# A macaron block with attention: float32 projections, GpSimd normalising both row sets, VectorE's side work spread over a step's turns

## The chip, the cores and the metric

One NeuronCore of a Trainium2 chip runs the whole program in one launch. The metric is device time in microseconds; lower is better. A kernel's time is the median of its runs on the device. In the profile PE is TensorE, DVE VectorE, ACT ScalarE, POOL GpSimd and SP SyncE; all are in-order queues that wait for each other through semaphores.

## The reference

The input is x, 16 sequences of 256 tokens of 128 features, in float32. The block adds half a mixture-of-experts feed-forward (8 experts, the best 2 of a softmax gate), then causal attention with 16 heads of 8 features, then again half the same feed-forward, each on a layer-normalised x:

```python
def heads(W):
    return (x @ W).reshape(B, S, NUM_HEADS, D_K).transpose(0, 2, 1, 3)
Q, K, V = (heads(WQ), heads(WK), heads(WV))
score = jnp.einsum('bhqd,bhkd->bhqk', Q, K) / jnp.sqrt(jnp.asarray(D_K, x.dtype))
score = score + mask
score = score - jnp.max(score, axis=-1, keepdims=True)
score = jnp.exp(score)
score = score / jnp.sum(score, axis=-1, keepdims=True)
out = jnp.einsum('bhqk,bhkd->bhqd', score, V)
return out.transpose(0, 2, 1, 3).reshape(B, S, E) @ WO

x = x + 0.5 * ffn(layernorm(x))
x = x + attention(layernorm(x))
x = x + 0.5 * ffn(layernorm(x))
```

## The kernel before

x stays in SBUF as 32 tiles of 128 tokens (`X`); four tiles make a group, so there are 8 groups, and a group holds two sequences. The order of work on every engine is written out by hand: each engine has its own function for each stage, and the engines meet at semaphores. Products that need more than float16 precision are made of split inputs: a high float16 part and a low one, hence three matmuls (`split_product`) where one would do.

The program runs in three stretches. The first feed-forward ends at about 215 us of the profile. The attention follows, to about 476 us, as 16 steps (`step`), one for each sequence b. The second feed-forward ends the program. Side work of the stages beside it is woven into the attention's steps: the last rows of the first feed-forward (gathered by POOL, added to x by `add` on DVE), and the routing for the second.

A step has eight turns (u on PE and ACT, k on DVE, slot on POOL), one for each pair of heads. In a turn PE makes the scores of a later sequence (`score_products`, `score_masks`, four turns ahead of the step), then the transposed scores of this one (`score_t_products`, `score_t_masks`), and then what else the turn has. DVE takes the row maxima of the first (`row_max`, L1310), ACT the exponential of the second (`exp`, L941). The scores have one buffer: the next `score_products` waits for the last `row_max` (`s_reduced`), and a `row_max` waits for its scores (`s_ready`).

What else there is in a turn matters here:

- `o_back` on PE in turns 1 and 3 transposes the finished sequence's output back (L1838), and `o_norm` on DVE in the same turns (RECIPROCAL L1324, then L1326) divides it by its sum. `o_transpose` (turn 5), ACT's `o_high` and DVE's `o_low` split it again, and `o_project` (turn 7) multiplies it by WO; `x_add` on DVE ends the step.
- In an even step (q even) the layer norm of group G+2 for the attention's own input: DVE's `ln_stat` (turn 0) and `ln_mean_of` (turn 1), POOL's `layer_norm` (a power of -1/2), DVE's `normalise` (turn 4, four tiles, L1043), PE's `x_transpose`, ACT's `x_high` and DVE's `x_low`. `project` makes Q and K in turns 1 and 3 of the next, odd step, and V in turn 3 of the even step after; it stands ahead of `o_back` in PE's queue. `q_high`, `k_high` (ACT) and `q_low`, `k_low` (DVE, turns 2 and 4) split Q and K.
- In an odd step from b = 3 on the routing of a finished group (`route`): DVE's `row_stats` and `row_means` in turn 0, POOL's `route_norm`, DVE's `normalise_rows` in turns 2 and 3 (L1068), ACT's `rows_high`, DVE's `rows_low` (turn 5), PE's `transpose_rows` (5 and 6), ACT's `transposed` (6), PE's `gate` and DVE's `logits` (7).
- POOL also clamps the combined maxima (`clamp`, slot 3, after DVE's `combine_max`); PE's `max_transpose` in turn 4 waits for it, ahead of `values`, the product with V. In steps 0 to 7 POOL issues four gathers a step, in steps 11 to 15 up to seven scatters.

```python
for k in range(PAIRS):                     # DVE, step
    ahead = score_bank(b, q, k)
    if ahead is not None:
        row_max(*ahead)
...
            dve.wait_ge(m1_freed, m1_use(b - 1) + 5)
            row_stats(route, buf, range(TILES))
            row_means(1, route, buf)
```

Of the kernel before, what the change touches and what calls it, by code (L numbers as in the profile page):

```python
# [101 lines left out]
def build_macaron(nc, x_in, w_up1, w_up3, w_down, w_small, out, batches):  # L102
# [8 lines left out]
    with ctx:  # L111
# [38 lines left out]
        xh = sb("xh", [P, 2, GTOK], F16)  # L150
        xl = sb("xl", [P, 2, GTOK], F16)
# [43 lines left out]
        oh = sb("oh", [P, SEQ], F16)  # L195
        ol = sb("ol", [P, SEQ], F16)
# [111 lines left out]
        oh_done = sem("oh_done")  # L308
        ol_done = sem("ol_done")
# [275 lines left out]
        def _(pool):  # L585
# [50 lines left out]

            def route_norm(s, g, buf):
# [66 lines left out]
            for d, (s, t, k) in enumerate(GATHERS[0]):  # L704
                pool.wait_ge(y_ready, done(gather_unit(0, d), D_HID))
                gather(s, t, [k])
                if d in (14, 20):
                    layer_norm(d // 20)

# [7 lines left out]
            def step(b, q, G, scores=True, ln=True, gathers=(), route=None, scatters=(None, ())):  # L717
                first, moments = scatters
                for slot in range(PAIRS):
                    if slot == 3 and scores:  # L720
                        clamp(b + 1, q + 1)
                    if slot == 2 and q % 2 == 0 and ln:
                        layer_norm(G + 2)
# [19 lines left out]
            route_norm(1, GROUPS - 1, GROUPS % 2)  # L743
            assert sent == 2 * RT[2]
# [9 lines left out]
        def _(act):  # L754
# [11 lines left out]
            s_.activation(wsh[:, :], wsmall_f[:, :], ACT.Copy, scale=WSCALE).then_inc(w_hi, 1)  # L766

            def x_high(use, par):
                act.wait_ge(m0_ready, done(use))
                s_.activation(xh[:, par, :], bank[:, B_M0, :], ACT.Copy).then_inc(m0_hi, 1)  # L770
# [130 lines left out]
            def q_high(G, par):  # L901
                act.wait_ge(m0_ready, done(m0_use(G, 1)))
                s_.activation(qksplit[:, par, 1, :], bank[:, B_M0, :], ACT.Copy, scale=1.0 / WSCALE)\
                    .then_inc(m0_hi, 1)

            def k_high(G, par):
                act.wait_ge(m0_ready, done(m0_use(G, 2)))
                s_.activation(qksplit[:, par, 2, :], bank[:, B_M0, :], ACT.Copy, scale=1.0 / WSCALE)\
                    .then_inc(m0_hi, 1)

            def v_copy(G, par):
# [3 lines left out]
                             ACT.Copy, scale=1.0 / WSCALE).then_inc(m0_freed, 1)  # L915
# [15 lines left out]
            def o_high(use):  # L931
                act.wait_ge(m1_ready, done(use))
                s_.activation(oh[:, :], bank[:, B_M1, 0:SEQ], ACT.Copy).then_inc(oh_done, 1)

            def step(b, q, G, prev=True, route=None):
                for u in range(PAIRS):
# [6 lines left out]
                    if u == 0 and prev:  # L943
                        o_copy(b - 1, q - 1, 1)
                    if q % 2 == 1 and G_ok(G + 2):
# [15 lines left out]
                    if u == 5:  # L961
                        if prev:
                            o_high(m1_use(b) + 3)
                        o_copy(b, q, 0)
                    if q % 2 == 0 and u == 5 and G_ok(G + 2):
                        x_high(m0_use(G + 2), (q // 2) % 2)
                    if u == 6 and route is not None:
                        transposed(route)

            def first_groups(slot):  # L970
                first = NT[1] - 6
                if slot == first:
                    x_high(m0_use(0), 0)
# [7 lines left out]
                if slot == first + 4:  # L981
                    x_high(m0_use(1), 1)
# [10 lines left out]
            for b in range(batches):  # L993
                step(b, b % 4, b // 2, prev=b > 0, route=b // 2 - 1 if b % 2 and b > 1 else None)
# [13 lines left out]
            for i in range(LAG):  # L1008
                ahead(U_SECOND + i, U_SECOND, U_END)
                if i == 0:  # L1010
                    o_high(M1_TAIL + 2)
# [6 lines left out]
        def _(dve):  # L1018
# [8 lines left out]
            v_.scalar_tensor_tensor(wsl[:, :], wsmall_f[:, :], WSCALE, wsh[:, :], ALU.mult, ALU.subtract)\  # L1027
                .then_inc(w_lo, 1)
# [7 lines left out]
            def ln_mean_of(n, t):  # L1036
                hold(dve, ln_stats, TILES * n + t + 1)
                v_.bn_aggr(meanvar[:, t, :], stats[:, t, :]).then_inc(ln_mean, 1)

            def normalise(n, t, tile):  # L1040
                if t == 0:
                    dve.wait_ge(rstd_done, done(n))
                v_.tensor_scalar(xn[:, t, :], x_tile(tile), meanvar[:, t, 0:1], rstd[:, t:t + 1],  # L1043
                                 ALU.subtract, ALU.mult).then_inc(xn_done, 1)

            def x_low(n_hi, use, par):
                dve.wait_ge(m0_hi, done(n_hi))
                v_.tensor_tensor(xl[:, par, :], bank[:, B_M0, :], xh[:, par, :], ALU.subtract)\
                    .then_inc(m0_freed, 1)


            def hi_use(g):
                return 3 * g
# [5 lines left out]
            def row_means(s, g, buf):  # L1059
                for t in range(TILES):  # L1060
# [3 lines left out]
            def normalise_rows(g, buf, tiles=range(TILES)):  # L1064
                dve.wait_ge(r_rstd_done, done(GROUPS + g))
                dve.wait_ge(xs_lo, GROUPS + g)
                for t in tiles:
                    v_.tensor_scalar(r_xn[:, g % 2, t, :], x_tile(TILES * g + t),  # L1068
                                     r_meanvar[:, buf, t, 0:1], r_rstd[:, buf, t:t + 1], ALU.subtract, ALU.mult)\
                        .then_inc(r_xn_done, 1)  # L1070
# [226 lines left out]
            def q_low(G, par):  # L1297
                dve.wait_ge(m0_hi, done(3 * G + 1))
                v_.scalar_tensor_tensor(qksplit[:, par, 0, :], bank[:, B_M0, :], 1.0 / WSCALE,
# [681 lines left out]
```

## Time and profile before

| | |
|---|---|
| median of 3 runs | 650.75 us (644.14 to 651.97) |
| profiled execution: device time | 648.96 us |
| its span, first to last instruction | 647.2 us |
| busy in the span: PE / DVE / ACT / POOL | 77% / 71% / 59% / 42% |
| granted TensorE clock, mean | 0.963 of full speed |

The device time of the profiled execution is 1.8 us more than its span; what is worked out from the rows is set against it. Times in the rows are microseconds from the span's start. In a timeline's row the first number is the start, the second the length of the merged instructions; in brackets stands how long the engine was idle ahead of it, and what ended that. In a grouped row the two numbers behind the bar are busy time in us and the mean ns of one.

### The profile page before, as it was taken

To read this page: it belongs to the slowest core of one execution; us is meant where nothing else is said; L and a number is where in the kernel's file an instruction comes from. 1 tells how busy PE (TensorE), PEld (TensorE's weight loads), DVE (VectorE), ACT (ScalarE), POOL (GpSimd) and SP (SyncE) were. 2 spreads that over 40 slices of the span, in tenths; PEclk is the share of its full clock that TensorE was granted. 3 is DMA by queue.
4 is the path that set the end of the run, shared out by engine and by line. 5 is a ranking of instruction groups with operands and counts; after the bars stand their busy time and mean duration, and the time that the engine had idled before them with its cause. 6 is when DMAs were issued, how large, how long until landed. Compare 5 with 4: busy or idle time off the path is not lost.

```text
span 647.2 us, 21068 instructions
## 1 busy us (share of the span) xinstructions
PE 498.2 (77%) x7950; PEld 390.5 (60%) x7950; DVE 460.2 (71%) x1089; ACT 382.3 (59%) x723; POOL 270.3 (42%) x322
## 2 busy tenths in 40 slices
PE   1329778899877577887888986777677889888994
PEld 1327657678766345555555664555356679677783
DVE  5646864465575877898989899766357566477887
ACT  5956545566555155665766665655565467467665
POOL 7464355650654032333432110454515530566662
PEclk9999889999898868999999999998999899999998
DMA  9981943635853321374422020210034455643232
GB/s 271 310 273 37 284 81 95 136 107 124 164 116 107 106 66 44 109 208 133 137 62 73 27 84 3 93 53 31 35 75 119 115 115 132 135 113 94 67 82 54
DMA packets 124992, 72.29 MB, mean 112 GB/s; under 512 B 51936, under 2 KB 118752, under 8 KB 124896
## 3 DMA queue, kind: packets, MB, share of 16 engines
q1 hardware_dynamic: 117984, 56.78, 33.0%
q0 software_dynamic: 6912, 14.17, 8.1%
q8 instruction: 67, 1.10, 0.8%
q14 instruction: 29, 0.24, 0.1%
HBM read 18.88 MB, written 34.87 MB: 83 GB/s over the span
## 4 chain that ended last, share of the span: by engine, by line
PE 24%; DVE 23%; issue 6%; ACT 4%; another core or an unknown queue 2%; DVEq 1%; DMA 1%; POOL 0%; ACTq 0%; POOLq 0%
DVE negmax L1310 10%; PE bank L1520 4%; PE bank L1518 3%; PE bank L1519 3%; DVE pt L1185 2%; PE bank L1761 2%; PE bank L1659 2%; DVE X L1202 2%; ACT pt L941 1%; PE bank L1651 1%; PE bank L1653 1%; PE bank L1838 1%; PE bank L1791 1%; PE bank L1823 1%
## 5 line engine op out<-in xcount | busy, mean ns | idle before, releaser
L691 POOL DMA_INDIRECT yg<-sorted_y,row x108 | 110.4, 1022 | 142.8 <-PE bank L1800 51.8
L1193 DVE SCALAR_TENSOR_TENSOR pt<-bank,pt 128x512 f32<-128x512 f32 x122 | 84.2, 691 | 106.4 <-PE bank L1520 54.4
L941 ACT ACTIVATE pt<-bank 128x768 f32<-128x768 f32 x128 | 103.8, 811 | 87.2 <-PE bank L1800 82.3
L677 POOL DMA_INDIRECT sorted_x<-xs,row x108 | 113.1, 1047 | 96.9 <-ACT pt L829 36.0
L1310 DVE TENSOR_REDUCE negmax<-bank 128x6 f32<-128x768 f32 x128 | 121.4, 951 | 27.0 <-PE bank L1778 23.5
L823 ACT ACTIVATE pt<-bank 128x512 f32<-128x512 f32 x122 | 72.9, 598 | 37.3 <-PE bank L1520 30.6
L1651 PE MATMUL bank<-w2h,pt 128*128 (+1 forms) x488 | 73.4, 221 | 14.0 <-ACT pt L829 10.9
L1185 DVE TENSOR_TENSOR pt<-pt 128x512 f16<-128x512 f32 x122 | 83.4, 683 | 0.3 <-ACT pt L829 0.3
L1761 PE MATMUL bank<-zc 63*64 63x128 f16 (+1 forms) x1024 | 48.0, 264 | 40.6 <-DVE negmax L1310 33.4
L829 ACT ACTIVATE pt<-pt 128x512 f16<-128x512 f32 x122 | 76.8, 630 | 2.0 <-DVE pt L1193 1.5
L1653 PE MATMUL bank<-w2l,pt 128*128 (+1 forms) x488 | 72.3, 221 | 2.3 <-issue 2.1
L836 ACT ACTIVATE yb<-bank 128x256 f32<-128x256 f32 x82 | 31.4, 383 | 57.8 <-PE bank L1659 26.9
L1761 PEld LDWEIGHTS bank<-zc 63*64 63x64 f16 x1024 | 19.4, 108 | 70.8 <-DVE negmax L1310 52.4
L1651 PEld LDWEIGHTS bank<-w2h,pt 128*128 128x128 f16 x488 | 48.3, 99 | 22.5 <-issue 20.1
L1659 PE MATMUL bank<-w2h,pt 128*128 (+1 forms) x488 | 49.2, 223 | 13.3 <-DVE pt L1185 7.9
L1518 PE MATMUL bank<-pt,w1h 128*128 128x256 f16 x164 | 46.7, 285 | 10.5 <-DVE logit L1080 7.1
L1791 PE MATMUL bank<-zc 64*64 64x256 f16 (+1 forms) x1024 | 50.0, 249 | 4.5 <-ACT pt L941 4.1
L1653 PEld LDWEIGHTS bank<-w2l,pt 128*128 128x128 f16 x488 | 48.1, 99 | 5.4 <-issue 2.4
L1519 PE MATMUL bank<-pt,w1h 128*128 128x256 f16 x164 | 46.7, 285 | 0.3 <-issue 0.3
L1520 PE MATMUL bank<-pt,w1l 128*128 128x256 f16 x164 | 46.6, 284 | 0.0
L1518 PE MATMUL bank<-pt,w3h 128*128 128x256 f16 x164 | 46.2, 282 | 0.0
L1520 PE MATMUL bank<-pt,w3l 128*128 128x256 f16 x164 | 46.0, 280 | 0.2 <-issue 0.2
(181 smaller groups left out, 1304.3 us busy)
## 6 DMA issues: line engine op xcount, KB each, us to landing
sorted_y<-yb SPq DMA_DIRECT2D x82, 128.0 KB
zc<-qk_rows SPq DMA_DIRECT2D x96, 64.0 KB
sorted_x<-zeros SPq DMA_DIRECT2D x2, 2944.0 KB, 14.1
qk_rows<-qksplit SPq DMA_DIRECT2D x8, 512.0 KB
sorted_x<-zeros SPq DMA_DIRECT2D x1, 2432.0 KB, 11.5
sorted_x<-zeros SPq DMA_DIRECT2D x1, 2176.0 KB, 10.3
X<-x_in SPq DMA_DIRECT2D x8, 256.0 KB, 5.5
zc<-w_up SPq DMA_DIRECT2D x8, 256.0 KB, 6.8
```

The lines of the kernel that those rows point to most:

```text
L677: ps.indirect_dma_start(out=sorted_x[s], out_offset=bass.IndirectOffsetOnAxis(ap=row[:, s, k, t:t + 1], axis=0), in_=xs[:, R0[s] + t, :], ...
L691: ps.indirect_dma_start(out=yg[:, a % D_YG, k, :], out_offset=None, in_=sorted_y[s], in_offset=bass.IndirectOffsetOnAxis(ap=row[:, s, k, t ...
L829: s_.activation(hidh[:, n % D_HID], prod[:, n % D_H], ACT.Copy).then_inc(hi_done, 1)
L941: s_.activation(pt[:, hg, (u % 2) * 768:(u % 2 + 1) * 768].rearrange("p (a n) -> p a n", a=2), bank[:, B_ST:B_ST + 2, 0:384], ACT.Exp, sca ...
L1185: v_.tensor_tensor(hidl[:, q], prod[:, n % D_H], hidh[:, q], ALU.subtract)\
L1193: v_.scalar_tensor_tensor(prod[:, n % D_H], bank[:, B_H3 + n % 2, :], 1.0 / WSCALE, silu[:, n % D_H], ALU.mult, ALU.mult).then_inc(prod_do ...
L1310: v_.tensor_reduce(negmax[:, q % 2, k], bank[:, b0:b0 + 2, 0:384].rearrange("p a (s k) -> p a s k", k=P), AX.X, ALU.max, negate=True).then ...
L1518: t_.matmul(dst, ah, bh, start=True, stop=False)
L1520: return t_.matmul(dst, al, bh, start=False, stop=True)
L1651: t_.matmul(dst[u], hidh[:, q, toks[u][c]], w2h[:, cols], start=u + c == 0, stop=False, skip_group_check=True)
L1653: t_.matmul(dst[u], hidh[:, q, toks[u][c]], w2l[:, cols], start=False, stop=False, skip_group_check=True)
L1761: t_.matmul(bank[side(g), b0 + a, qb * P:(qb + 1) * P + qb * P], zc[rows, par, 0, u, q0 + HALF * g:q0 + HALF * (g + 1)], zc[rows, par, 1, ...
```

## The change

Q, K, V and the output projection multiply float32 by float32 in one matmul each instead of three float16 ones; the low parts `xl` and `ol` and the DVE instructions that make them go, and ACT's copies write float32 (`xt`, `ob`) and free the bank themselves. The four normalising instructions of a group move from DVE to POOL in both places. `row_means` moves from turn 0 to turn 1 of an odd step, behind `o_norm`; the attention's statistics are spread over turns 0, 1 and 2 of an even step; `rows_low` moves from turn 5 to 6; the additions of gathered rows move from turns 5 and 7 to 4 and 6 in even steps, and each step now takes one that was its predecessor's. The gate of a route (`transposed`, `gate`, `logits`) moves from the odd step's turns 6 and 7 into turns 0 to 2 of the next even one, and `x_transpose` from turn 5 to 6.

```diff
+            def normalise_rows(g, buf):
+                pool.wait_ge(r_rstd_done, done(GROUPS + g))
+                pool.wait_ge(xs_lo, GROUPS + g - 1)
+                for t in range(TILES):
+                    ps.tensor_scalar(r_xn[:, g % 2, t, :], X[:, (TILES * g + t) * D:(TILES * g + t + 1) * D],
+                                     r_meanvar[:, buf, t, 0:1], r_rstd[:, buf, t:t + 1], ALU.subtract, ALU.mult)\
+                        .then_inc(r_xn_done, 1)
...
                     if slot == 1 and route is not None:
                         route_norm(1, *route)
+                        normalise_rows(*route)
...
-            s_.activation(wsh[:, :], wsmall_f[:, :], ACT.Copy, scale=WSCALE).then_inc(w_hi, 1)
+            s_.activation(wsh[:, 4 * D:NSMALL], wsmall_f[:, 4 * D:NSMALL], ACT.Copy, scale=WSCALE).then_inc(w_hi, 1)
...
-                    last = split_product(bank[:, B_M0, :], wsh[:, w], wsl[:, w], xh[:, par, :], xl[:, par, :])
+                    last = t_.matmul(bank[:, B_M0, :], wsmall_f[:, w], xt[:, par, :], start=True, stop=True)
...
-                        last = split_product(bank[:, B_M0, toks], xh[:, par, toks], xl[:, par, toks],
-                                             wsh[:, WV], wsl[:, WV])
+                        last = t_.matmul(bank[:, B_M0, toks], xt[:, par, toks], wsmall_f[:, WV], start=True, stop=True)
...
-                    last = split_product(bank[:, B_M1, toks], oh[:, toks], ol[:, toks], wsh[:, WO], wsl[:, WO])
+                    last = t_.matmul(bank[:, B_M1, toks], ob[:, toks], wsmall_f[:, WO], start=True, stop=True)
...
-                    if prev and k == 6:
-                        o_low(b)
...
-                            row_means(1, route, buf)
-                        if k == 2:
-                            normalise_rows(route, buf, range(2))
-                        if k == 3:
-                            normalise_rows(route, buf, range(2, TILES))
-                        if k == 5:
-                            rows_low(1, route)
+                        if k == 1:
+                            row_means(1, route, buf)
+                        if k == (5 if last else 6):
+                            rows_low(1, route)
```

VectorE in the first turns of an odd step (step 5), before; L1057 and L1062 are `row_stats` and `row_means`, L1299 is `q_low`, L1068 `normalise_rows`:

```order
L1057 BN_STATS r_stats<-X 128x6 x4
L1062 BN_AGGR r_meanvar<-r_stats 128x2 x4
L1310 TENSOR_REDUCE negmax<-bank 128x6
L1324 RECIPROCAL rden<-bank 128x16
L1326 TENSOR_TENSOR on<-bank,rden 128x128
L1310 TENSOR_REDUCE negmax<-bank 128x6
L1299 SCALAR_TENSOR_TENSOR qksplit<-bank,qksplit 128x512
L1068 TENSOR_SCALAR r_xn<-X,r_meanvar,r_rstd 128x128 x2
L1310 TENSOR_REDUCE negmax<-bank 128x6
```

and the same place in the changed kernel:

```order
L1063 BN_STATS r_stats<-X 128x6 x4
L1310 TENSOR_REDUCE negmax<-bank 128x6
L1324 RECIPROCAL rden<-bank 128x16
L1326 TENSOR_TENSOR on<-bank,rden 128x128
L1070 BN_AGGR r_meanvar<-r_stats 128x2 x4
L1310 TENSOR_REDUCE negmax<-bank 128x6
L1299 TENSOR_TENSOR qksplit<-bank,qksplit 128x512
L1310 TENSOR_REDUCE negmax<-bank 128x6
```

The four aggregations now stand between `o_norm` and the next row maximum, and the two normalising instructions ahead of the third one are gone.

GpSimd in the same step, before; L691 is a gather, L640 and L646 are `route_norm`, L713 is `clamp`:

```order
L691 DMA yg<-sorted_y,row 128x128 x4
L640 TENSOR_SCALAR r_var_eps<-r_meanvar 128x4
L646 TENSOR_TENSOR r_rstd<-r_var_eps,minus_half 128x4
L713 TENSOR_SCALAR negmax_h<-negmax 128x32
L691 DMA yg<-sorted_y,row 128x128 x4
```

and in the changed kernel, where L653 and L659 are `route_norm`, L646 is `normalise_rows` and L727 is `clamp`:

```order
L704 DMA yg<-sorted_y,row 128x128 x4
L653 TENSOR_SCALAR r_var_eps<-r_meanvar 128x4
L659 TENSOR_TENSOR r_rstd<-r_var_eps,minus_half 128x4
L646 TENSOR_SCALAR r_xn<-X,r_meanvar,r_rstd 128x128 x4
L727 TENSOR_SCALAR negmax_h<-negmax 128x32
L704 DMA yg<-sorted_y,row 128x128 x4
```

Four instructions over 128x128 have come in ahead of the clamp for which PE waits.

VectorE in turns 3 to 7 of the even step before it (step 4), before; L1043 is `normalise`, L1202 an addition, L1332 `o_low`, L1048 `x_low`, L1336 `x_add`:

```order
L1326 TENSOR_TENSOR on<-bank,rden 128x128
L1310 TENSOR_REDUCE negmax<-bank 128x6
L1043 TENSOR_SCALAR xn<-X,meanvar,rstd 128x128 x4
L1310 TENSOR_REDUCE negmax<-bank 128x6
L1202 SCALAR_TENSOR_TENSOR X<-yg,weight,X 128x128 x2
L1310 TENSOR_REDUCE negmax<-bank 128x6
L1332 TENSOR_TENSOR ol<-bank,oh 128x256
L1048 TENSOR_TENSOR xl<-bank,xh 128x512
L1310 TENSOR_REDUCE negmax<-bank 128x6
L1202 SCALAR_TENSOR_TENSOR X<-yg,weight,X 128x128 x2
L1336 SCALAR_TENSOR_TENSOR X<-bank,X 128x256
```

and in the changed kernel, where L1332 is `x_add`:

```order
L1326 TENSOR_TENSOR on<-bank,rden 128x128
L1310 TENSOR_REDUCE negmax<-bank 128x6
L1202 SCALAR_TENSOR_TENSOR X<-yg,weight,X 128x128 x2
L1310 TENSOR_REDUCE negmax<-bank 128x6 x2
L1202 SCALAR_TENSOR_TENSOR X<-yg,weight,X 128x128 x2
L1310 TENSOR_REDUCE negmax<-bank 128x6
L1332 TENSOR_TENSOR X<-bank,X 128x256
```

Normalising, `o_low` and `x_low` have left; one turn has nothing beside its row maximum.

## Rows read from the trace of the kernel before

**Rows 1.** Groups by line and shape, whole span: the VectorE instructions that leave

```profile
L1068 DVE TENSOR_SCALAR r_xn<-X,r_meanvar,r_rstd 128x128 f32<-128x128 f32 x32 | 9.5, 358 | 0.0
...
L1043 DVE TENSOR_SCALAR xn<-X,meanvar,rstd 128x128 f32<-128x128 f32 x32 | 9.1, 356 | 0.3 <-POOL rstd L635 0.3
...
L1332 DVE TENSOR_TENSOR ol<-bank,oh 128x256 f16<-128x256 f32 x16 | 6.7, 416 | 3.9 <-ACT oh L933 3.9
...
L1048 DVE TENSOR_TENSOR xl<-bank,xh 128x512 f16<-128x512 f32 x8 | 5.5, 682 | 0.0
```

**Rows 2.** Timeline of VectorE, step 4 (even)

```profile
292.70 0.95 DVE L1310 TENSOR_REDUCE negmax<-bank 128x6 f32<-128x768 f32 x1
...
297.70 0.96 DVE L1310 TENSOR_REDUCE negmax<-bank 128x6 f32<-128x768 f32 x1 [0.58 <-PE bank L1778]
...
299.13 0.26 DVE L1324 RECIPROCAL rden<-bank 128x16 f32<-128x16 f32 x1 [0.25 <-PE bank L1838]
...
300.49 1.11 DVE L1043 TENSOR_SCALAR xn<-X,meanvar,rstd 128x128 f32<-128x128 f32 x4
```

**Rows 3.** Timeline of VectorE, step 5 (odd) and the first row maximum of step 6

```profile
307.50 0.95 DVE L1310 TENSOR_REDUCE negmax<-bank 128x6 f32<-128x768 f32 x1
308.37 0.86 DVE L1057 BATCH_NORM_STATS2 r_stats<-X 128x6 f32<-128x128 f32 x4
309.15 0.41 DVE L1062 BATCH_NORM_AGGREGATE r_meanvar<-r_stats 128x2 f32<-128x6 f32 x4
...
310.43 0.26 DVE L1324 RECIPROCAL rden<-bank 128x16 f32<-128x16 f32 x1
...
310.98 0.96 DVE L1310 TENSOR_REDUCE negmax<-bank 128x6 f32<-128x768 f32 x1
...
315.05 0.95 DVE L1310 TENSOR_REDUCE negmax<-bank 128x6 f32<-128x768 f32 x1
...
317.45 0.73 DVE L1202 SCALAR_TENSOR_TENSOR X<-yg,weight,X 128x128 f32<-128x128 f32 x2
318.21 0.69 DVE L1075 TENSOR_TENSOR xs<-r_xn,xs 128x512 f16<-128x512 f32 x1
...
322.35 0.41 DVE L1336 SCALAR_TENSOR_TENSOR X<-bank,X 128x256 f32<-128x256 f32 x1
322.68 0.95 DVE L1310 TENSOR_REDUCE negmax<-bank 128x6 f32<-128x768 f32 x1
```

**Rows 4.** Timeline of TensorE, turn 1 of step 5: scores, Q, `o_back`

```profile
308.51 0.36 PE L1761 MATMUL bank<-zc 63*64 63x128 f16 x8 [0.40 <-DVE negmax L1310]
...
309.13 0.39 PE L1518 MATMUL bank<-xh,wsh 128*128 128x512 f16 x1
...
309.79 0.60 PE L1838 MATMUL bank<-ident,ot 128*128 128x128 f32 x4
```

**Rows 5.** Timeline of TensorE: V and `o_back` in step 4, `values` and next scores in step 5

```profile
297.80 0.23 PE L1518 MATMUL bank<-wsh,xh 128*128 128x128 f16 x1
...
298.49 0.61 PE L1838 MATMUL bank<-ident,ot 128*128 128x128 f32 x4
...
319.29 0.64 PE L1823 MATMUL bank<-pt,vaug 128*32 128x256 f32 x8
319.75 0.40 PE L1826 MATMUL bank<-pt,vaug 128*32 128x128 f32 x8
320.08 0.36 PE L1761 MATMUL bank<-zc 63*64 63x128 f16 x8
```

**Rows 6.** Groups by line and shape, GpSimd: its nearest operations

```profile
L646 POOL TENSOR_TENSOR r_rstd<-r_var_eps,minus_half 128x4 f32<-128x4 f32 x16 | 17.0, 1065 | 0.7
...
L713 POOL TENSOR_SCALAR negmax_h<-negmax 128x32 f16<-128x32 f32 x16 | 5.4, 338 | 55.3 <-DVE negmax L1317 55.3
...
L594 POOL CAST ident_h<-ident 128x128 f16<-128x128 f32 x1 | 0.3, 289 | 0.1
```

**Rows 7.** Timeline of VectorE at the program's start

```profile
4.99 0.70 DVE L1027 SCALAR_TENSOR_TENSOR wsl<-wsmall_f,wsh 128x520 f16<-128x520 f32 x1 [4.99 <-ACT wsh L766]
```

More of the change, by code:

```diff
@@ L944, in step @@
                         o_copy(b - 1, q - 1, 1)
+                    if u == 0 and routed is not None:
+                        transposed(routed)
                     if q % 2 == 1 and G_ok(G + 2):
@@ L1357, in step @@
                             k_low(G + 2, (q // 2) % 2)
-                    if k in (5, 7) and adds:
-                        add(*adds[k // 7])
+                    if k == (5 if odd else 4) and adds[0]:
+                        add(*adds[0])
+                    if k == (7 if odd else 6) and adds[1]:
+                        add(*adds[1])
+                    if k == 2 and routed is not None:
+                        logits(routed)
                     if route is not None:
+                        last = b + 1 == batches
                         if k == 0:
@@ L1425, in first_groups @@
                     attention_norm(0)
-                if slot == first + 1:
-                    for t in range(TILES):
-                        normalise(0, t, t)
-                if slot == first + 2:
-                    x_low(hi_use(0), m0_use(0), 0)
                 if slot == first + 3:
@@ L1435, in first_groups @@
                     k_low(0, 0)
-                if slot == first + 5:
-                    for t in range(TILES):
-                        normalise(1, t, TILES + t)
-                if slot == first + 6:
-                    x_low(hi_use(1), m0_use(1), 1)
                 if slot == first + 7:
@@ L1463, in _ @@
             product(U_SECOND)
-            o_low(batches)
             product(U_SECOND + 1)
@@ L1873, in step @@
                         o_back(b, q, m1_use(b), u // 2)
+                    if u == 1 and routed is not None:
+                        gate(routed)
                     if u == 4:
@@ L1881, in step @@
                         o_transpose(m1_use(b) + 3)
-                    if q % 2 == 0 and u == 5 and G_ok(G + 2):
+                    if q % 2 == 0 and u == 6 and G_ok(G + 2):
                         x_transpose(G + 2, m0_use(G + 2))
-                    if u in (5, 6) and route is not None:
-                        transpose_rows(route, [u - 5])
+                    first = 5 if last else 6
+                    if u in (first, first + 1) and route is not None:
+                        transpose_rows(route, [u - first])
                     if u in (2, 4, 6):
@@ L1888, in step @@
                     if u == 7:
-                        if route is not None:
+                        if route is not None and last:
                             gate(route)
@@ L1929, in _ @@
             for b in range(batches):
-                step(b, b % 4, b // 2, prev=b > 0, route=b // 2 - 1 if b % 2 and b > 1 else None)
+                step(b, b % 4, b // 2, prev=b > 0, route=b // 2 - 1 if b % 2 and b > 1 else None,
+                     routed=b // 2 - 2 if b % 2 == 0 and b > 2 else None)
             values(batches - 1, 3, 3)
```

128 lines of the change are left out of this document (58 added, 70 removed).

## The prediction

> **What bounds the kernel now.** I read the page's chain of work first: its largest single item is the row maximum L1310, so the attention stretch is the place to look. Then the timeline of one engine at a time through two steady steps, 4 and 5, because each step repeats. Step 4 runs from 292.70 to 307.50, 14.80 us [rows 2, 3]; step 5 from 307.50 to 322.68, 15.18 us [rows 3].
>
> A turn is a loop between two engines with one buffer: row maximum (0.95), TensorE's next scores, next row maximum. Where VectorE has nothing else, the scores take 0.58 us of idle time ([rows 2], the start at 297.70), so the shortest turn is 0.96 + 0.58 = 1.54, and a step of eight could be 12.3. What VectorE does beside a maximum is free up to 0.58 us and costs its excess above. So the four normalising instructions at 300.49, 1.11 long, cost some 0.4 after overlaps [rows 2]; an addition and `rows_low` together, 317.45 to 318.90, cost 0.8 [rows 3].
>
> The second thing to see is that TensorE is in this loop too. In turn 1 of step 5 the maximum ended at 308.45; the scores began at 308.51, Q at 309.13, `o_back` at 309.79 and ended at 310.39 [rows 4]; the reciprocal that needs it began at 310.43 [rows 3]. VectorE had been kept busy by statistics and aggregations until then, so no idle time shows: two chains of equal length. In turn 3 of step 4, with V ahead of `o_back`, the reciprocal did wait, 0.25 us [rows 2].
>
> **The change part by part.**
>
> *What leaves VectorE*: 9.5 + 9.1 + 6.7 + 5.5 = 30.8 us of recorded time over the whole program [rows 1]. Instructions overlap by about 0.09 us, so 88 of them occupy some 23 us; a quarter of the normalising instructions and some of the others lie outside the steps, which leaves about 20 us. That is the most this part can give.
>
> *Float32 matmuls.* `values` shows the price: a call issues four matmuls of 256 columns side by side, the trace records eight, and the next row starts 0.46 us later [rows 5]. So 512 columns cost about 0.92, and four times 128 the same. Q now takes 309.13 to 309.79, 0.66 [rows 4]; V 297.80 to 298.49, 0.69 [rows 5]. Each of Q, K and V becomes longer by about 0.25. All three stand ahead of `o_back` in TensorE's queue, and so on the chain to the reciprocal. I take all of it as late. The bounds: 0.15, if the start of the 0.46 is mostly filling, and 0.7, if float32 stationaries of full width do not overlap as these narrow ones do. The output projection grows by a tenth or so at the end of a step, where additions hide it.
>
> *An odd step*, counted from the end of its first maximum (308.45 in step 5):
> - Reciprocal: 1.98 before; 2.24 with the longer Q. Then `o_norm` 0.55, as from 310.43 to 310.98 [rows 3], and now the four aggregations behind it, about 0.35 of their 0.41. The third maximum starts at 3.14 instead of 2.53: **0.6 lost**. Moving the aggregations out of turn 0 takes away work that the wait for TensorE hid.
> - Third to fifth maximum: 310.98 to 315.05 is 4.07 before. Now a maximum (0.96), the same chain with K (2.24), `o_norm` (0.55): 3.75, since no normalising is behind it. 0.3 gained.
> - Fifth to the next step's first: 7.63 before. Now 1.54; 1.63 with an addition; 1.62, where TensorE's scores, four transposes and `values` are longest; 1.98 with addition and `x_add` (0.96 + 0.73 + 0.41 less overlaps [rows 3]): 6.77. 0.9 gained.
>
> Together **0.6 gained**.
>
> *An even step*: turns of 1.54 (three statistics), 1.74 (`o_norm` and the fourth), 1.54, then 2.2 (2.24 from a maximum's end to the reciprocal through V, plus `o_norm` 0.55, less the 0.58 that the turn before it counts), 1.63 (addition), 1.54, 1.9 (on TensorE scores 0.62, 308.51 to 309.13, and `x_transpose` about 0.5, as the 0.60 of four such transposes [rows 4]; `values` 0.79, 319.29 to 320.08 [rows 5]) and 1.54: 13.6 against 14.80. **1.2 gained.** The late gate fits: ACT has the exponential, `o_copy` and the copy of the transposed rows in turn 0, and TensorE waits for them some 0.2 in turn 1, below the 1.74.
>
> *POOL.* No row shows four tile instructions on it. The nearest one of that size, a cast of 128x128, took 0.289; the clamp over 32 strided columns 0.338; the power 1.065 [rows 6]. I take 0.3, by the cast, so 1.2 a group. In an odd step the aggregations end at about 3.2, the power at 4.7, the normalising at 5.9; the clamp's own input comes at 5.9, and TensorE wants it at 6.7. So it is hidden, up to 0.46 an instruction. Behind it in POOL's queue wait the clamp, then TensorE's `max_transpose` and `values`; from there on each 0.1 costs 0.4 in each of six odd steps. In the even step the clamp stands ahead of the normalising, and `x_transpose` comes two turns later.
>
> The rows of a cast and of VectorE's own instruction, 0.289 and 0.358, put the two engines level. The Trainium skill, page "GPSIMD Engine Reference", section "4.1 Engine selection", says elementwise work on a tile belongs on VectorE, with GpSimd about half as fast on two-input operations and near line rate on one-input ones; this instruction has one tensor input, so the trace and the second half of the rule agree, but its two per-partition scalars are not in any row. By the first half the sum is that of the second rival.
>
> *The rest.* The start: VectorE waits 4.99 us for ACT's copy of the small weights, then splits 520 columns in 0.70 [rows 7]; both shrink to 8 columns. At most 1.0 gained, at least nothing, since the loads of x may set the pace there; I take 0.5, the middle. Five projections ahead of the attention, 0.25 each, in places where TensorE also waits: 0.5 lost. Steps 0 and 1: 0.3 lost. The tail's `o_low`: 0.3 gained.
>
> *Sum.* Steps 2, 4, 6: -3.6. Steps 3, 5, 7: -1.8. Steps 8 to 15 have no additions but the first; there the chains through TensorE set the turns, and what they lose and what VectorE gives back are level: 0, between -5 and +4 (the upper end is step 13, where two scatters also stand ahead of the clamp). Rest: 0.0. So -5.4 against the profiled execution's 648.96: 643.6, rounded to **643.5**. That execution lies 1.8 under the median of the three runs, so against the median the gain reads as 1.1%. About 2% is what a measurement of this kernel can tell from no change, so the forecast is a small gain within that.
>
> **The rivals.**
>
> *All that leaves VectorE is on the path* (faster). For it: the row maximum heads the chain, and most turns in rows 2 and 3 start without idle time on VectorE. Against: the reciprocal's wait [rows 2], and the 0.58 floor. 648.96 - 20 = 629.
>
> *POOL ahead of the clamp* (slower). Place: slot 1 of the odd steps 3 to 13, clamp queued behind the normalising. Price: 0.46 an instruction is free; at 0.69 the loss, 6 x 4 x 0.23 = 5.5, eats the gain; at the power's 1.065 it is 6 x 4 x 0.6 = 14.5, with step 13's scatters 16: 660. For it: the operation is new on POOL, and the power on four columns shows that an instruction there can cost 1 us. Against: the cast. It ends slower than before from 0.69 on. At 0.72, twice VectorE's 0.358, it gives 650: no change. (That factor is the Trainium skill's, from the section named above.)
>
> *The float32 products eat it.* At 0.7 longer per product, twelve in steps 1 to 11 and six V's: 0.45 more than forecast x 18 = 8 lost, so 651. For it: they lie on the chain in turns 1 and 3. Against: four float32 transposes, each with a new stationary, take 0.60 [rows 4].
>
> **How the numbers follow.** Forecast, 638 to 649: 0.55. Everything on the path, about 629: 0.20. POOL, 648 to 665: 0.13. Float32 chain, 648 to 653: 0.12. The range of 8 in 10 reaches halfway into the first and over most of the last: 632 to 654. Faster by over 2%, below 637.7: the first rival and a little of the forecast's lower end, 0.21. Slower by over 2%, above 663.8: the upper part of the POOL rival, 0.04. Within 2%: 0.75.
>
> **What would show it.** In an even step about 13.6, in an odd one about 14.6 between first maxima; a maximum without side work 0.58 after the last one; in turn 1 of odd steps VectorE idle ahead of the reciprocal, and aggregations behind it; float32 matmuls of 512 columns recorded twice, about 0.45 each; POOL's tile instructions near 0.3 and its clamp still ended by VectorE. It is wrong if the clamp follows straight behind the normalising, if Q takes over 1.1, or if even steps stay above 14.3.

## The result, and the profile after

The change makes the kernel slower. Over ten runs each the changed kernel takes 671.98 us in the median (668.59 to 675.71) and the kernel before 647.58 (643.52 to 652.33); the ratio is 1.038, with a 95% interval of 1.033 to 1.043. The profiled execution of the changed kernel took 666.18 us, less than any of its ten runs, with a span of 664.2; the one before took 648.96 and 647.2. So 17.0 us of span are to be found; what is left of the 24.4 us between the medians is in no trace here. The mean granted clock of TensorE is 0.949, before 0.963.

I cut both spans at row maxima (L1310, 128 of them, counted from 0; step b begins with number 8(b+1)+4, its turn k lasts from number 8(b+1)+4+k to the next) and at units of the feed-forwards (DVE's `product`, counted from 0). Each length is a difference of two starts in a timeline of VectorE.

| stretch | before | after | difference |
|---|---|---|---|
| start to unit 56, near the end of the first feed-forward | 208.64 | 207.45 | -1.2 |
| unit 56 to row maximum 12 (the attention's first groups) | 21.60 | 25.26 | +3.7 |
| steps 0 to 2 | 46.83 | 45.85 | -1.0 |
| steps 3, 5, 7, 9 | 60.01 | 65.24 | +5.2 |
| steps 4, 6, 8, 10 | 59.50 | 61.20 | +1.7 |
| steps 11 and 12 | 34.15 | 35.14 | +1.0 |
| step 13 | 17.27 | 19.93 | +2.7 |
| row maximum 124 to unit 64 (the end of the attention) | 48.62 | 55.07 | +6.4 |
| unit 64 to the end | 150.60 | 149.10 | -1.5 |

In the traces of this document the first stretch takes 207.5 to 212.8 us and the last 149.1 to 154.8, so the differences of -1.2 and -1.5 say nothing.

**The price on GpSimd.** The groups by line and shape of GpSimd, as [rows 6] showed them before, where the normalising had no row:

```profile
L639 POOL TENSOR_SCALAR xn<-X,meanvar,rstd 128x128 f32<-128x128 f32 x32 | 25.6, 809 | 0.2
L646 POOL TENSOR_SCALAR r_xn<-X,r_meanvar,r_rstd 128x128 f32<-128x128 f32 x32 | 25.2, 796 | 0.8
...
L727 POOL TENSOR_SCALAR negmax_h<-negmax 128x32 f16<-128x32 f32 x16 | 5.4, 338 | 24.7 <-DVE negmax L1317 24.6
```

One instruction takes 0.80 us where VectorE took 0.357 [rows 1] and where I had taken 0.3 from a cast. The clamp's last column says the rest: the idle time ahead of it has fallen from 55.3 [rows 6] to 24.7 us, because in most steps it no longer waits for VectorE. In odd steps it stands behind the normalising, in even ones behind the power, which comes later now.

**An odd step.** GpSimd and VectorE in step 5 (310.51 to 327.00), to be held against [rows 3]:

```profile
314.97 0.24 POOL L653 TENSOR_SCALAR r_var_eps<-r_meanvar 128x4 f32<-128x4 f32 x1 [1.26 <-DVE r_meanvar L1070]
315.30 1.04 POOL L659 TENSOR_TENSOR r_rstd<-r_var_eps,minus_half 128x4 f32<-128x4 f32 x1
316.44 3.14 POOL L646 TENSOR_SCALAR r_xn<-X,r_meanvar,r_rstd 128x128 f32<-128x128 f32 x4
319.55 0.34 POOL L727 TENSOR_SCALAR negmax_h<-negmax 128x32 f16<-128x32 f32 x1
```

```profile
313.74 0.26 DVE L1324 RECIPROCAL rden<-bank 128x16 f32<-128x16 f32 x1 [0.38 <-PE bank L1820]
...
314.24 0.52 DVE L1070 BATCH_NORM_AGGREGATE r_meanvar<-r_stats 128x2 f32<-128x6 f32 x4
314.68 0.93 DVE L1310 TENSOR_REDUCE negmax<-bank 128x6 f32<-128x768 f32 x1
...
317.18 0.18 DVE L1317 TENSOR_TENSOR negmax<-negmax 128x16 f32<-128x16 f32 x1
...
319.25 0.68 DVE L1304 TENSOR_TENSOR qksplit<-bank,qksplit 128x512 f16<-128x512 f32 x1
321.45 0.96 DVE L1310 TENSOR_REDUCE negmax<-bank 128x6 f32<-128x768 f32 x1 [1.52 <-PE bank L1760]
```

The clamp's input is there at 317.36 (`combine_max`, L1317), the clamp starts at 319.55, straight behind the last normalising instruction. TensorE, in its timeline of the same place, and Q with `o_back` in turn 1:

```profile
312.14 1.12 PE L1720 MATMUL bank<-xt,wsmall_f 128*128 128x512 f32 x2
313.10 0.60 PE L1820 MATMUL bank<-ident,ot 128*128 128x128 f32 x4
...
319.94 0.22 PE L1792 MATMUL bank<-ident_h,negmax_h 128*16 128x128 f16 x1 [1.48 <-POOL negmax_h L727]
```

TensorE waits 1.48 us for the clamp, and the next scores stand behind it, so VectorE's row maximum waits 1.52. Q's product holds `o_back` back by 0.96 us, from 312.14 to 313.10, against 0.66 before [rows 4].

**An even step.** VectorE in step 4 (295.12 to 310.51), the maxima that end turns 1 and 6, and GpSimd's normalising (L639) with the two gathers (L704) behind it, around the start of turn 6 (306.32):

```profile
299.19 0.96 DVE L1310 TENSOR_REDUCE negmax<-bank 128x6 f32<-128x768 f32 x1 [0.45 <-PE bank L1760]
...
308.89 0.96 DVE L1310 TENSOR_REDUCE negmax<-bank 128x6 f32<-128x768 f32 x1 [0.96 <-PE bank L1760]
```

```profile
302.44 3.17 POOL L639 TENSOR_SCALAR xn<-X,meanvar,rstd 128x128 f32<-128x128 f32 x4
305.78 1.09 POOL L704 DMA_INDIRECT yg<-sorted_y,row  x1 [0.17 <-issue]
307.17 0.96 POOL L704 DMA_INDIRECT yg<-sorted_y,row  x1 [0.30 <-issue]
```

The wait at 308.89 is a strange one: the mask product L1760 that ends it is on record from 307.87 to 308.09, in a row like this (TensorE, same stretch):

```profile
307.67 0.36 PE L1743 MATMUL bank<-zc 63*64 63x128 f16 x8
307.86 0.27 PE L1758 MATMUL bank<-causal,ident_b 64*64 64x256 bf16 x1
307.87 0.22 PE L1760 MATMUL bank<-causal,ident_b 64*64 64x128 bf16 x1
```

Elsewhere a row maximum starts 0.2 us behind its mask; here it is 0.8. The completion came late, and TensorE's own rows do not tell. The Trainium skill, page "Perfetto Trace Analysis", section "Summary: the profiler window per engine type", says that a TensorE window closes with an estimated end, not an observed one; the trace agrees, 308.09 on record against a waiter released at 308.89. Who waits is the better clock here.

**The end of the attention.** GpSimd and ScalarE in the last step; L690 is a scatter, L957 the exponential:

```profile
478.94 0.23 POOL L653 TENSOR_SCALAR r_var_eps<-r_meanvar 128x4 f32<-128x4 f32 x1 [3.43 <-DVE r_meanvar L1070]
...
480.41 3.13 POOL L646 TENSOR_SCALAR r_xn<-X,r_meanvar,r_rstd 128x128 f32<-128x128 f32 x4
483.72 1.09 POOL L690 DMA_INDIRECT sorted_x<-xs,row  x1 [0.18 <-issue]
...
488.91 0.96 POOL L690 DMA_INDIRECT sorted_x<-xs,row  x1 [0.30 <-issue]
```

```profile
485.54 0.82 ACT L957 ACTIVATE pt<-bank 128x768 f32<-128x768 f32 x1
486.24 1.04 ACT L820 ACTIVATE xth<-bank 128x1024 f16<-128x1024 f16 x1
490.74 0.81 ACT L957 ACTIVATE pt<-bank 128x768 f32<-128x768 f32 x1 [3.46 <-remote]
```

GpSimd waits 3.43 us for the aggregations, which now stand behind `o_norm`, then normalises for 3.13, and five scatters that were due meanwhile follow one behind the other, 1.3 to 1.4 us apart. Beside them ScalarE waits 3.46 us for scores ("remote": no record releases it) that TensorE has on record by 487.06. In the kernel before the same five came at 464.71 to 472.17, at least 1.5 us apart, all but the first released by TensorE.

The wait is not all of it. From the exponential at 490.74 to unit 64 takes 24.41 us, where the kernel before takes 22.53 (474.08 to 496.61), so 1.9 of the 6.4 us lie behind the wait. TensorE's granted clock there is 0.79 in place of 1.00. Two of its rows of the last step, the same product `values` (L1805) ahead of the wait and behind it:

```profile
485.81 0.64 PE L1805 MATMUL bank<-pt,vaug 128*32 128x256 f32 x8
...
491.60 1.08 PE L1805 MATMUL bank<-pt,vaug 128*32 128x256 f32 x8 [3.08 <-ACT pt L957]
```

TensorE stood idle for 3.08 us, and from 491 to 500 its granted clock is 0.50, the lower of its two levels.

### The profile page after: what moved, and what is told of

Read it like the earlier page. It is cut to its first block and busy times, and to the rows that moved or that the text cites. A ratio compares the mean times of both kernels' runs of the same rounds, so it can differ in the third digit from the quotient of the medians.

```text
span 664.2 us, 20882 instructions
## 1 busy us (share of the span) xinstructions
PE 512.0 (77%) x7870; PEld 398.5 (60%) x7870; DVE 436.7 (66%) x1001; ACT 382.7 (58%) x723; POOL 320.1 (48%) x386
## 5 line engine op out<-in xcount | busy, mean ns | idle before, releaser
L704 POOL DMA_INDIRECT yg<-sorted_y,row x108 | 110.4, 1022 | 126.9 <-DMA sorted_y<-yb 42.2
L690 POOL DMA_INDIRECT sorted_x<-xs,row x108 | 112.3, 1040 | 92.3 <-ACT pt L847 36.0
L957 ACT ACTIVATE pt<-bank 128x768 f32<-128x768 f32 x128 | 103.7, 810 | 87.7 <-PE bank L1782 81.9
L1310 DVE TENSOR_REDUCE negmax<-bank 128x6 f32<-128x768 f32 x128 | 121.7, 954 | 49.2 <-PE bank L1760 46.8
L1743 PE MATMUL bank<-zc 63*64 63x128 f16 (+1 forms) x1024 | 48.2, 265 | 32.8 <-DVE negmax L1310 30.2
L1634 PEld LDWEIGHTS bank<-w2h,pt 128*128 128x128 f16 x488 | 48.2, 99 | 24.0 <-issue 21.8
L1502 PE MATMUL bank<-pt,w3h 128*128 128x256 f16 x164 | 46.6, 284 | 1.3 <-issue 1.2
L1501 PE MATMUL bank<-pt,w3h 128*128 128x256 f16 x164 | 46.4, 283 | 0.1
## 6 DMA issues: line engine op xcount, KB each, us to landing
sorted_x<-zeros SPq DMA_DIRECT2D x1, 2176.0 KB, 10.8
```

Source lines behind the costliest of these rows:

```text
L690: ps.indirect_dma_start(out=sorted_x[s], out_offset=bass.IndirectOffsetOnAxis(ap=row[:, s, k, t:t + 1], axis=0), in_=xs[:, R0[s] + t, :], ...
L704: ps.indirect_dma_start(out=yg[:, a % D_YG, k, :], out_offset=None, in_=sorted_y[s], in_offset=bass.IndirectOffsetOnAxis(ap=row[:, s, k, t ...
L957: s_.activation(pt[:, hg, (u % 2) * 768:(u % 2 + 1) * 768].rearrange("p (a n) -> p a n", a=2), bank[:, B_ST:B_ST + 2, 0:384], ACT.Exp, sca ...
L1310: v_.tensor_reduce(negmax[:, q % 2, k], bank[:, b0:b0 + 2, 0:384].rearrange("p a (s k) -> p a s k", k=P), AX.X, ALU.max, negate=True).then ...
L1501: t_.matmul(dst, ah, bh, start=True, stop=False)
L1502: t_.matmul(dst, ah, bl, start=False, stop=False)
```

## The experiments

Ratios are to the kernel before, run on the same chip, with 95% intervals. Where a turn or a step is given, it is from the run's own trace, cut as above.

**1. All normalising back on VectorE** (rows in turns 2 and 3, the attention's in turn 4), the rest of the change as it is.

```diff
-                        normalise_rows(*route)          # GpSimd, slot 1
...
+                        if k == 2:                      # VectorE
+                            normalise_rows(route, buf, range(2))
+                        if k == 3:
+                            normalise_rows(route, buf, range(2, TILES))
...
+                        if k == 4:
+                            for t in range(TILES):
+                                normalise(n, t, tile + t)
```

> The changed kernel with both normalisings back on VectorE (rows in turns 2 and 3 of odd steps, the attention's in turn 4 of even ones); everything else of the change stays. Theory: the 64 instructions at 0.80 us in GpSimd's queue make the loss, at three places (about 2.5 us before the attention, 1.5 in each odd step, some 7 where the attention ends), so this runs at 645 to 655 us, level with the kernel before (647.6). Rival, the float32 products and the spreading lose the time: it stays above 662.

Measured: 1.012 (1.004 to 1.019). Two thirds of the loss go, but not all: 662.9 us, with the kernel before at 652.8 on that chip, is above the 645 to 655 expected. The stretch ahead of row maximum 12 is back at 21.3 us and step 5 at 15.4, as the theory has it; the end of the attention stays at 55.2, and even steps 4 and 6 are at 15.8, partly by my own doing: turn 4 now holds normalising and an addition, 2.66 us.

**2. Only the normalising moves**, from the kernel before.

> The kernel before with nothing changed but the normalising, which goes to GpSimd at the same places as in the changed kernel (rows behind route_norm in slot 1, the attention's behind the clamp in slot 3). Theory: slower than before, 652 to 662 us; less than the changed kernel's 672 because the aggregations in turn 0 let GpSimd begin 1.5 us earlier. Rival, GpSimd's place in the queue is harmless: 640 to 648, since VectorE is relieved.

Measured: 1.034 (1.026 to 1.042), more than expected: this part alone costs nearly as much as the whole change. Here `x_transpose` still stands in turn 5 and waits for GpSimd (3.1 us in steps 2, 4 and 6, before 2.1 to 2.2), and in steps 2 and 4 an addition (VectorE's timeline, turn 7 of step 4, a turn of 7.0 us) waits for a gather that GpSimd issued behind the normalising:

```profile
327.11 0.74 DVE L1214 SCALAR_TENSOR_TENSOR X<-yg,weight,X 128x128 f32<-128x128 f32 x2 [4.91 <-DMA yg<-sorted_y,row]
```

That gather was issued by 320.21. Steps 2 and 4 are also the two in which SyncE issues a fill of zeros (L440) at the time of these gathers, at 282.38 and here, landing 10.8 us later:

```profile
317.88 0.39 SPq L440 DMA_DIRECT2D sorted_x<-zeros  x1
```

In the kernel before this fill comes at 302.76, behind the gathers of its turns 4 and 5 (300.01 and 301.86), and step 6, which has no fill, takes 1.97 us in turn 7 here as before. So some 8 us of this version's loss (turn 7 of steps 2 and 4) come with that meeting and are no part of the changed kernel's loss, where no addition in the attention waits for a gather. That the fill holds the gather up was not tested.

**3. Only the float32 products.**

> The kernel before with nothing changed but the float32 products of Q, K, V and the output, with the low parts gone. Theory: 640 to 650 us, within 1% of before: each product of 512 columns is 0.2 to 0.5 us longer on the chain to o_norm, and the low parts' time comes back. Rival, the products are the loss: 660 or more.

Measured: 1.002 (0.998 to 1.006). Turn 1 of odd steps grows from 1.50 to 1.75, turn 3 of even ones from 1.93 to 2.23, turn 6 of even ones falls from 1.80 to 1.53 where `o_low` and `x_low` are gone. That rival is out.

**4. `normalise_rows` behind the clamp.**

```diff
-                        normalise_rows(*route)          # slot 1
...
+                    if slot == 3 and route is not None and b + 1 < batches:
+                        normalise_rows(*route)          # behind clamp
```

> The changed kernel with normalise_rows moved behind the clamp in odd steps (slot 3) and ACT's rows_high one turn later; the last step as it was. Theory: TensorE's wait for the clamp in turn 4 (1.5 us, six steps) goes, and the time falls by 6 to 10 us to 662 to 666. Rival, the wait only moves to rows_high and the transposes behind it: 668 to 674.

Measured: 1.038 (1.031 to 1.046): nothing gained. My theory missed: turn 4 of step 5 did fall, from 3.07 to 1.60, but turn 6 rose from 1.53 to 2.50 and turn 7 from 1.98 to 3.58. Turn 6 is the rival's. TensorE waits in it for `rows_high` (L809) ahead of the transposes of the rows (L1514), and step 9, which has no gathers, takes 2.47 us there too:

```profile
325.21 0.40 PE L1514 MATMUL bank<-ident_h,xs 128*128 128x128 f16 x4 [0.66 <-ACT xs L809]
```

Turn 7 goes with the gathers: it takes 2.36 and 2.71 us in steps 3 and 7 and 1.54 in step 9. GpSimd's timeline in step 5 (L727 is the clamp, L704 the gathers):

```profile
320.42 0.34 POOL L727 TENSOR_SCALAR negmax_h<-negmax 128x32 f16<-128x32 f32 x1 [1.22 <-DVE negmax L1322]
320.75 3.15 POOL L646 TENSOR_SCALAR r_xn<-X,r_meanvar,r_rstd 128x128 f32<-128x128 f32 x4
324.08 1.09 POOL L704 DMA_INDIRECT yg<-sorted_y,row  x1 [0.17 <-issue]
325.47 0.96 POOL L704 DMA_INDIRECT yg<-sorted_y,row  x1 [0.30 <-issue]
```

The 3.15 us now stand ahead of the gathers, and these run back to back. That turn 7 is longest in step 5 has another cause beside: the granted clock in it is 0.58, in steps 3 and 7 1.00.

**5. `row_means` back in turn 0**, GpSimd still normalising both sets.

```diff
-                        if k == 1:
-                            row_means(1, route, buf)
+                            row_means(1, route, buf)    # k == 0, behind row_stats
```

> The changed kernel with row_means back in turn 0 of an odd step, ahead of the maximum of turn 1; GpSimd still normalises both sets. Theory: the aggregations no longer follow o_norm (turn 1 from 2.28 to about 1.8 us) and GpSimd ends 1.5 us earlier, so the wait for the clamp (turn 4, 3.07) shrinks to 1.6 to 2.0; with the end of the attention, where the aggregations also wait for o_norm, some 13 us in all: ratio to the kernel before about 1.02. Rival, GpSimd is late whatever stands ahead of it: ratio 1.03 to 1.04.

Measured: 1.020 (1.013 to 1.027), nearly as the theory has it for odd steps: turn 1 of step 5 is 1.75, turn 4, at 2.35, above what I had expected, the step 15.08 against 16.49; step 9, without gathers, is 13.88 against 15.63. The end of the attention, where I had counted on some microseconds, stays at 54.7: scatters still queue behind 3.1 us of normalising there.

**6. The changed kernel without the gathers of steps 0 to 7.**

> The changed kernel without the 32 gathers of steps 0 to 7; the additions there take what the buffers held, so those rows are not the reference's. Theory: TensorE's completions come late while GpSimd issues a gather, and that is what makes even steps 4 and 6 longer than step 8: without it steps 4 and 6 fall from 15.4 and 15.2 to 13.7 to 14.0 us, odd steps 5 and 7 by 0.5 to 1, together 7 us, and the trace shows no completion over 0.3 us behind its record in steps 2 to 7. Rival, the gate in turns 0 to 2 and the additions make even steps long: steps 4 and 6 stay above 15.

Measured: 1.021 (1.015 to 1.026). Steps 2, 4 and 6 take 13.76, 13.87 and 13.87 us, level with step 8 (13.73). VectorE at the same turn 6 as above:

```profile
307.49 0.96 DVE L1312 TENSOR_REDUCE negmax<-bank 128x6 f32<-128x768 f32 x1 [0.47 <-PE bank L1762]
```

Its mask is on record from 307.10 to 307.32: 0.2 us ahead, not 0.8. Turn 1, with the gate in it, takes 1.63 in place of 2.45. No completion of TensorE's in steps 2 to 7 is over 0.3 us behind its record. Odd steps 5 and 7 lose only 0.35, less than expected.

**7. The kernel before without the same gathers.**

> The kernel before without the 32 gathers of steps 0 to 7 (the additions there take what the buffers held, so those rows are not the reference's). Theory: much of an even step's 14.8 us before was not VectorE's work but TensorE's late completions beside a gather, so without gathers steps 4 and 6 fall to 13.6 to 14.0 us with normalising, x_low and additions all still on VectorE, level with the changed kernel without gathers (13.9): the gain forecast for even steps was never to be had. Rival, VectorE's work made them long: 14.4 or more.

Measured: 0.990 (0.983 to 0.996). Steps 4 and 6 take 14.15 and 14.14 us in place of 14.81 and 14.90, just outside what I had expected; odd steps 5 and 7 do not change (15.18 and 15.16). In the kernel before, the maximum that ends turn 5 of step 4 waits:

```profile
303.73 0.96 DVE L1310 TENSOR_REDUCE negmax<-bank 128x6 f32<-128x768 f32 x1 [0.62 <-PE bank L1778]
```

Its mask is on record until 302.94, 0.8 us ahead. Without gathers this turn takes 1.63 in place of 2.21, and the wait is gone. So the whole change is worth 0.3 us in an even step without gathers, 14.15 to 13.87, and beside gathers it loses 0.6, 14.81 to 15.38.

**8. All normalising on VectorE, `row_means` in turn 0, the attention's normalising in turn 5.**

> The changed kernel with all normalising on VectorE, row_means in turn 0 and the attention's normalising in turn 5, which has no addition. Theory: nothing of the loss is left but the 0.3 us of each float32 projection, against shorter late turns: ratio 0.99 to 1.01. Rival, the spreading itself costs (the gate in turns 0 to 2): 1.01 to 1.03.

Measured: 1.011 (1.004 to 1.017). Odd step 5 15.02, the end of the attention 49.3: both healed. Steps 4 and 6 keep 15.3 and 15.5, with 2.43 and 2.45 in turn 1, the gate's. Its profiled execution also takes 3 us more in step 10 (19.91) than the changed kernel (16.87): in turns 5 to 7 the granted clock is 0.82 in place of 1.00, and TensorE had waited 2.57 us there for the normalised tiles. The two theories meet at 1.01, and the interval reaches into both. The rows of steps 4 and 6 speak for the rival, but what it blames, the gate, is moved back in experiment 10 and brings nothing.

**9. Hybrid: rows on VectorE, the attention's normalising on GpSimd inside the steps, `row_means` in turn 0.**

> Rows normalised on VectorE, the attention's on GpSimd in the steps and on VectorE before them; row_means in turn 0. Theory: behind the clamp in an even step GpSimd's normalising is harmless, so this is as fast as the version with all of it on VectorE or up to 3 us faster: ratio 0.985 to 1.005. Rival, GpSimd's instructions also delay the gathers behind them: 1.01 or more.

Measured: 1.005 (1.001 to 1.009). Behind the clamp of an even step GpSimd's normalising does little harm: step 8 takes 13.77 us here and 14.15 in experiment 8, and steps 4 and 6, beside gathers, are level with it (15.35 and 15.55).

**10. The hybrid with the gate back in odd steps.**

> The hybrid (rows on VectorE, the attention's normalising on GpSimd in the steps, row_means in turn 0) with the gate back in turns 6 and 7 of odd steps. Theory: turn 1 of steps 4 and 6 falls from 2.43 to 1.9 us, because there the gate waited behind ACT's copy that a gather had delayed; odd steps grow by 0.2 to 0.5: no change against the hybrid, ratio to before 0.998 to 1.008. Rival, the gate's place is what is left of the loss: 0.99 to 0.997.

Measured: 1.003 (1.000 to 1.005). Turn 1 of steps 4 and 6 is 1.89 and 1.95, step 10 falls from 16.87 to 16.12; odd steps grow from 14.86 to 15.60, more than expected. In sum the gate's place is worth nothing that these runs resolve.

**11. Two ends of the attention alone:** `normalise(0)` and `normalise(1)` on VectorE, and in the last step `row_means` in turn 0 and the rows on VectorE.

> The changed kernel with two places changed that lie apart: ahead of the attention normalise(0) and normalise(1) are on VectorE, and in the last step row_means is in turn 0 and the rows are normalised on VectorE in turns 2 and 3. Theory: from the last unit of the first feed-forward to the attention's row maximum 12 takes 21.4 us in place of 25.3; in the last step the five scatters come 1.6 us apart again, not one behind the other, and from row maximum 124 to unit 64 it takes 49 to 50 us in place of 55.1; odd steps stay at 16.3 to 16.6. Ratio to before 1.020 to 1.028. Rival, these places wait for something else: ratio 1.033 or more.

Measured: 1.018 (1.013 to 1.023), a little better than expected. Unit 56 to row maximum 12: 21.37 us. Row maximum 124 to unit 64: 48.17, with the five scatters 1.6 to 1.8 us apart, and from the last exponential to unit 64 21.62 us at a granted clock of 1.00. Odd steps 3, 5, 7 and 9 stay at 15.6 to 16.6.

**12. The changed kernel without the five scatters that follow `normalise_rows` in the last step.**

> The changed kernel without the five scatters that stand behind normalise_rows in the last step (the rows they would move stay zero, so those tokens are not the reference's). Theory: they run one behind the other beside TensorE's last products and hold its completions up for 3 us; without them the exponentials there come without the gap of 4 to 6 us, and from row maximum 124 to unit 64 it takes 50 to 52 us in place of 55.1. Rival, it is only the late rows: 54 to 55.

Measured, in a single execution: row maximum 124 to unit 64 takes 49.65 us, a little less than expected, though GpSimd normalises there as late as in the changed kernel. ScalarE at this place (L820 is `transposed`):

```profile
491.31 0.82 ACT L957 ACTIVATE pt<-bank 128x768 f32<-128x768 f32 x1
492.01 1.04 ACT L820 ACTIVATE xth<-bank 128x1024 f16<-128x1024 f16 x1
493.68 0.81 ACT L957 ACTIVATE pt<-bank 128x768 f32<-128x768 f32 x1 [0.63 <-PE bank L1782]
```

The wait of 3.46 us is 0.63 here, and from this exponential to unit 64 takes 21.96 us in place of 24.41, at a granted clock of 0.97. The run as a whole (671.44 us) shows no gain, as the second feed-forward behind it took 153.7 us against 149.1, within what this stretch varies by.

No version that computes the whole block beats the kernel before: the nearest, experiments 3, 9 and 10, are level with it within half a per cent.

## Why the prediction was wrong

*GpSimd's price.* The step that failed is "I take 0.3, by the cast". It measured 0.80, above the 0.69 from which my second rival ends slower. The range from the rows, 0.289 to 1.065, did hold it; I chose the end that looked like it by shape. The instruction differs from a cast in its two per-partition scalars, and the clamp, the only TENSOR_SCALAR of more than four columns among those rows, took 0.338 for 32 of them. The Trainium skill, page "GPSIMD Engine Reference", section "4.1 Engine selection", counts one-input operations as near line rate on GpSimd; this one took 2.2 times VectorE's 0.357, so here the measurement decides, and that page's half-speed rule for two inputs was nearer.

*The place of the loss in odd steps* was right: the clamp straight behind the normalising, 4 x (0.80 - 0.46) = 1.4 worked out, 1.48 measured. But this term is only 8 us in six steps, and by the rival's own sum 0.80 would have given 652. The measured median, 671.98, lies above even that rival's 665. The rest came from places where I priced a moved instruction only by its first waiter.

*Ahead of the attention* I had 0.5 for the float32 products and nothing for GpSimd; it is some 3.3, and experiment 11 gives it back. The 3.7 in the table is not quite that loss, as in the changed kernel unit 56 comes ahead of the second group's transposes and before it came behind them. From unit 51, ahead of both groups, to row maximum 12 it is 41.52 us before, 44.80 after and 41.32 in experiment 11. TensorE's waits ahead of `x_transpose` account for it:

```profile
193.02 1.11 PE L1497 MATMUL bank<-ident,xn 128*128 128x128 f32 x4 [5.26 <-POOL xn L639]
208.49 0.66 PE L1497 MATMUL bank<-ident,xn 128*128 128x128 f32 x4 [1.10 <-POOL xn L639]
```

In the kernel before they are 3.11 us and nothing. The difference, 3.25, is near to twice the 4 x 0.45 that a group's normalising has grown by.

*Step 13*, for which the POOL rival had some 1.5 us more by its two scatters, lost 2.7: turn 4 takes 7.2 us, the normalising and the two scatters standing ahead of the clamp, for which TensorE waits 4.69 us. With the rows on VectorE (experiment 9) the step takes 16.34. Steps 8 to 13 together, which the sum put at level, lost 6.1 us: 1.6 in step 9 and 2.7 in step 13 with the late clamp, 0.8 in step 10, which goes with the gate's new place (experiment 10 gives it back), and 1.0 in steps 11 and 12.

*The end of the attention* I had at 0.3 gained; it lost 6.4, the largest term. Two edits meet: the aggregations wait for `o_norm`, and the scatters queue behind the normalising. Undoing one alone left 55.2 (experiment 1) or 54.7 (experiment 5); both together gave 48.2 to 49.7 (experiments 8, 9 and 11). What the scatters then cost is shown by experiment 12: without them 5.4 us come back, 3.0 up to the last exponential and 2.4 behind it, at a clock that no longer falls as far. The prediction had no term for TensorE's clock.

*Odd steps otherwise*: turn 1 lost 0.78 where 0.6 was forecast, turns 2 and 3 gained 0.37 for 0.3, and turns 5 to 7 gained 0.56 in place of some 0.9.

*Even steps*: 13.6 was forecast from 14.80; 15.38 came. Turn by turn the sum was good where no gather is near: step 8 takes 13.73. The step that failed is that VectorE's excess makes 14.80. Experiment 7 shows 0.65 of it to go with the gathers, beside which TensorE's completions come late, and no relief of VectorE takes that away. Without gathers 0.28 of the 1.2 forecast is there, 14.15 to 13.87. Then the change put the gate behind ScalarE's `o_copy` in turn 1, which waits 0.85 us for a product that TensorE has on record by 295.63 (2.45 us against the 1.74 forecast; 1.63 without gathers), and pushed two gathers into turn 6 beside `x_transpose` (2.57 against 1.9; 2.07 without gathers). The copy in ScalarE's timeline:

```profile
296.62 0.60 ACT L936 ACTIVATE ot<-bank 128x512 f32<-128x512 f32 x1 [0.85 <-PE bank L1808]
```

"TensorE waits some 0.2 in turn 1, below the 1.74" is the sentence that missed it. Step 8 of the kernel before, without gathers, had 13.69 in its trace; it lacks the additions too, which leaves 14.15 to 13.69 to them.

*Float32* was sized well: 0.25 forecast for a product, 0.25 to 0.30 measured on the chain (experiment 3). The start gained nothing, within what I had bounded.

## What to carry to other kernels

An instruction that goes to another engine's in-order queue delays everything behind it there, and the first waiter is not the only one: list each later entry of that queue (clamp, gathers, scatters) with what it releases, at the ends of the program as well as in the steady step. A price for an operation the trace doesn't show belongs at the pessimistic row until it has been run alone. And before a stretch is put down to one engine's work, find a step of the same kind that lacks one ingredient: the step without gathers was there to be compared, though it lacked the additions too, and only a run that left out the gathers alone parted the two.

## What was not expected of the hardware

Beside GpSimd's gathers and scatters TensorE's completions arrive 0.3 to 1.5 us behind its records, and some 3.7 us beside five scatters in a row (487.06 on record, 490.74 the waiter); without them the lateness and the time are gone (experiments 6, 7 and 12). Not each of them does it: experiment 7 left the time of steps 5 and 7 unchanged, and the gathers in turns 0 and 1 of step 5 of the kernel before held nothing up. Whether it is the issue on GpSimd or the transfer, and what TensorE meets there, stays open; the experiments took both away together.

A long wait of TensorE's could cost more than its length, as its granted clock fell with it. In the last step `values` takes 1.08 us behind a wait of 3.08 and 0.64 ahead of it; in step 13, behind the wait of 4.69 for the clamp, the granted clock is down as well (0.67 over turn 4). Ahead of the attention four transposes take 1.11 us behind the wait of 5.26. In the kernel before the same four take 0.66 behind a wait of 3.11, so not each such wait was followed by it. None of the experiments holds the clock fixed.
